# Squares moved from GpSimd to ScalarE, and two running sums made one GpSimd addition

**Profiler page.** How to read it: one execution, slowest core, us unless ns; L and a number is a source line. 1 busy time by engine, 2 the same in 40 slices (tenths; PEclk the granted TensorE clock), 3 DMA queues, 4 the chain that set the end, 5 groups by cost and what they waited for, 6 DMA issues and landing times. The chain is left out here.

```text
span 3025.5 us, 157519 instructions
## 1 busy us (share of the span) xinstructions
PE 2683.5 (89%) x64345; PEld 2408.9 (80%) x64345; DVE 2270.3 (75%) x3787; ACT 1501.4 (50%) x2220; POOL 1717.0 (57%) x2324
## 2 busy tenths in 40 slices
PE   7879999898898988988989899888889999859999
PEld 3368888887888887888888788888788888849998
DVE  8967777776777777777777677777677777738888
ACT  4445555554555555555555455555455555513332
POOL 2046776766766766666666677666667777620000
PEclk9979999999999999999999999999999999979999
DMA  6547777777777777777777778777777878738777
GB/s 248 214 136 221 226 230 222 226 216 220 214 223 219 228 222 227 203 223 213 224 215 218 206 220 226 217 217 220 207 222 218 231 223 228 223 97 223 220 220 198
DMA packets 629667, 650.76 MB, mean 215 GB/s; under 512 B 46560, under 2 KB 461220, under 8 KB 625064
## 3 DMA queue, kind: packets, MB, share of 16 engines
q1 hardware_dynamic: 483496, 569.16, 63.6%
q10 hardware_dynamic: 145664, 73.41, 9.8%
HBM read 188.34 MB, written 152.06 MB: 113 GB/s over the span
## 5 line engine op out<-in xcount | busy, mean ns | idle before, releaser
L849 DVE TENSOR_TENSOR v_s<-ps_v,v_s 128x768 f16<-128x768 f32 x768 | 734.2, 956 | 469.7 <-ACT v_s L764 457.6
L764 ACT ACTIVATE v_s<-ps_v 128x768 f16<-128x768 f32 x768 | 622.0, 810 | 864.6 <-PE ps_v L662 854.6
L696 PE MATMUL ps_y<-band,vt 117*64 117x45 f16 (+1 forms) x40960 | 885.0, 205 | 179.9 <-issue 142.4
L696 PEld LDWEIGHTS ps_y<-band,vt 117*64 117x64 f16 x40960 | 816.6, 117 | 261.9 <-issue 208.4
L662 PE MATMUL ps_v<-wv_h,xn 128*128 128x128 f16 x9216 | 929.7, 222 | 45.2 <-issue 26.4
L662 PE MATMUL ps_v<-wv_l,xn 128*128 128x128 f16 x4608 | 834.2, 222 | 9.1 <-issue 9.1
L905 POOL TENSOR_TENSOR an<-e,ri 128x648 f32<-128x648 f32 x256 | 483.4, 1888 | 618.3 <-issue 335.1
L662 PEld LDWEIGHTS ps_v<-wv_h,xn 128*128 128x128 f16 x9216 | 749.6, 99 | 86.2 <-issue 35.7
L662 PEld LDWEIGHTS ps_v<-wv_l,xn 128*128 128x128 f16 x4608 | 458.7, 100 | 29.4 <-issue 8.2
L918 POOL TENSOR_TENSOR a_s<-an,a_s 128x648 f16<-128x648 f32 x256 | 376.3, 1470 | 112.2 <-ACT a_s L797 105.6
L672 PE MATMUL ps_l<-wq_h,xn 128*128 128x324 f16 x1024 | 303.6, 309 | 30.7 <-issue 13.0
(11 more groups left out here) (199 smaller groups left out, 2937.4 us busy)
## 6 DMA issues: line engine op xcount, KB each, us to landing
vt<-v_s SPq DMA_DIRECT2D x1024, 234.0 KB
a_scratch<-a_s SPq DMA_DIRECT2D x128, 648.0 KB, 6.1
vt<-v_s SPq DMA_DIRECT2D x256, 216.0 KB
band<-a_scratch SPq DMA_DIRECT2D x896, 50.6 KB
band<-a_scratch ACTq DMA_DIRECT2D x768, 50.6 KB
xc<-in_x SPq DMA_DIRECT2D x32, 1024.0 KB, 4.8
x_in<-in_x SPq DMA_DIRECT2D x256, 128.0 KB, 4.6
x_scratch<-x_s ACTq DMA_DIRECT2D x256, 128.0 KB, 4.3
```

The source lines that it names most:

```text
L696: last = pe.matmul(o[:, col:col + hi - lo, r:r + 3], vt[0:KT, slot // 2, t, row, 64 * h:64 * h + 64], win[:, h, l, lo:hi, :], start=tile = ...
L764: act.activation(vp[:, :, :, 0, :], ps_v[(u + g) % 2][:, 0:768].rearrange("p (q h d) -> p q h d", q=3, d=HD), ACT.Copy).then_inc(vhi_done, 1)
L849: dve.tensor_tensor(vp[:, :, :, 1, :], ps_v[(u + g) % 2][:, 0:768].rearrange("p (q h d) -> p q h d", q=3, d=HD), vp[:, :, :, 0, :], ALU.su ...
```

**Starting point.**

| quantity | before |
| --- | --- |
| time, median of 3 | 3043.47 us (3041.99 to 3054.46) |
| profiled execution | 3027.19 us, span 3025.5 us |
| TensorE busy | 2683.5 us, 89% of the span |
| VectorE busy | 2270.3 us, 75% |
| GpSimd busy | 1717.0 us, 57% |
| ScalarE busy | 1501.4 us, 50% |
| mean granted TensorE clock | 0.97 |

**Task.**

```python
def _csa(x, w_qkv, w_v, w_proj):            # layer 0, on _gn(x)
    att = softmax(einsum('bhwc,oc->bhwo', x, w_qkv) * scale)     # 9x9 weights, 4 heads
    v = einsum('pij,bnpj->bnpi', w_v, patches)                   # 9 neighbours
    out = einsum('bhnpq,bhnqd->bhnpd', att, v)
    ...                                                          # folded back over 3x3
    return einsum('bhwc,oc->bhwo', y, w_proj)

def _gn(v, G=32, eps=1e-5):
    m = jnp.mean(g, axis=(1, 2, 4), keepdims=True)
    s = jnp.var(g, axis=(1, 2, 4), keepdims=True)
    return ((g - m) / jnp.sqrt(s + eps)).reshape(v.shape)

x = x + _L0_conv_ref(_gn(x), ...)           # x is (4, 128, 128, 128); this sum is "x1" below
x = x + _L1_conv_ref(_gn(x), ...)           # binary convolution; its norms need sums of x1 and x1**2
```

**Change tried.**

`x1_s` gets a second half, into which ScalarE writes the squares of x1 at the end of its step, behind the start of x1's store. GpSimd no longer multiplies or adds twice: one addition of 512 elements a partition adds x1 and its square to `acc`. It stands between the rows' low part and the copies of the ends. The first of the two copies of the ends becomes an addition of zeros.

```diff
-        acc_sum = sb("acc_sum", [P, B, 256], F32)
-        acc_sq = sb("acc_sq", [P, B, 256], F32)
+        acc = sb("acc", [P, B, 2, 256], F32)
...
-                x1_s = sb("x1_s", [P, 4, 2, C], F32, c)
-                x1_sq = sb("x1_sq", [P, 256], F32, c)
+                x1_s = sb("x1_s", [P, 4, 2, 2, C], F32, c)
...
                             if valid(i, u, -6):                    # ScalarE, end of its step
                                 act.wait_ge(x1_done, s - 5)
-                                act.dma_start(x1_d[...], x1_s[:, slot]).then_inc(s_st[slot], 16)
+                                act.dma_start(x1_d[...], x1_s[:, slot, 0]).then_inc(s_st[slot], 16)
+                                after(act, stat_done, s - 9)
+                                act.activation(x1_s[:, slot, 1], x1_s[:, slot, 0], ACT.Square).then_inc(sq_done, 1)
...
-                            if valid(i, u, -7):                    # GpSimd, between an and a_s
-                                pool.tensor_tensor(sq_p, sq_p, x1_sq[:], ALU.add).then_inc(stat_done, 1)
...
                                 pool.tensor_copy(rows[:, 0, :, TILES:TILES + W], xv).then_inc(xhi_done, 1)
+                            if valid(i, u, -7):
+                                pool.wait_ge(sq_done, s - 6)
+                                after(pool, stat_done, s - 7)
+                            if valid(i, u, 2):
                                 pool.wait_ge(xhi_done, s + 3)
                                 pool.tensor_tensor(rows[:, 1, :, TILES:TILES + W], xv, rows[:, 0, :, TILES:TILES + W],
                                                    ALU.subtract).then_inc(xlo_done, 1)
+                            if valid(i, u, -7):
+                                slot, it = place(i, u, -7)
+                                acc_p = acc[:, bass.ds(it // IPI, 1)].rearrange("p a k c -> p (a k c)")
+                                pool.tensor_tensor(acc_p, acc_p, x1_s[:, slot].rearrange("p k r c -> p (k r c)"), ALU.add).then_inc(stat_done, 1)
+                            if valid(i, u, 2):
                                 pool.wait_ge(xlo_done, s + 3)
-                            if valid(i, u, -6):
-                                ...
-                                pool.tensor_tensor(x1_sq[:], x1p, x1p, ALU.mult).then_inc(sq_done, 1)
-                            if valid(i, u, 2):
-                                pool.tensor_copy(rows[:, :, :, 0:TILES - 1], rows[:, :, :, W + 1:W + TILES]).then_inc(ends_done, 1)
+                                pool.tensor_tensor(rows[:, :, :, 0:TILES - 1], rows[:, :, :, W + 1:W + TILES], zeros[:],
+                                                   ALU.add).then_inc(ends_done, 1)
                                 pool.tensor_copy(rows[:, :, :, W + TILES + 1:XW], rows[:, :, :, TILES:2 * TILES - 1]).then_inc(ends_done, 1)
-                            if valid(i, u, -6):
-                                pool.tensor_tensor(sum_p, sum_p, x1p, ALU.add).then_inc(sq_done, 1)
```

More of the change, by code:

```diff
@@ L238, in build_kernel @@
             spread = sb("spread", [P, JT, TILES], F32, l0)
+            zeros = sb("zeros", [P, 2, 2, TILES - 1], F16, l0)
             carry = sb("carry", [P, 2, 2, 256], F32, l0)
@@ L331, in _ @@
                         pool.memset(carry[:], 0.0).then_inc(s_cst, 1)
-                        pool.memset(acc_sum[:], 0.0).then_inc(s_cst, 1)
-                        pool.memset(acc_sq[:], 0.0).then_inc(s_cst, 1)
+                        pool.memset(zeros[:], 0.0).then_inc(s_cst, 1)
+                        pool.memset(acc[:], 0.0).then_inc(s_cst, 1)
                         pool.memset(band[:, 0].bitcast(U32), 0).then_inc(s_cst, 1)
@@ L806, in step @@
                                 act.wait_ge(x1_done, s - 5)
-                                act.dma_start(x1_d[bass.ds(2 * s - 12, 2)].rearrange("r w c -> w r c"), x1_s[:, slot]).then_inc(s_st[slot], 16)
+                                act.dma_start(x1_d[bass.ds(2 * s - 12, 2)].rearrange("r w c -> w r c"), x1_s[:, slot, 0]).then_inc(s_st[slot], 16)
+                                after(act, stat_done, s - 9)
+                                act.activation(x1_s[:, slot, 1].rearrange("p r c -> p (r c)"),
+                                               x1_s[:, slot, 0].rearrange("p r c -> p (r c)"), ACT.Square).then_inc(sq_done, 1)
                         run_steps(act, step)
@@ L869, in step @@
                                 after(dve, stat_done, s - 9)
-                                dve.tensor_tensor(x1_s[:, slot].rearrange("p r c -> p (r c)"), ps_m[:, 0:256],
+                                dve.tensor_tensor(x1_s[:, slot, 0].rearrange("p r c -> p (r c)"), ps_m[:, 0:256],
                                                   x_keep[:, bass.ds(it % XR, 1), slot].rearrange("p a r c -> p (a r c)"), ALU.add).then_inc(x1_done, 1)
@@ L896, in step @@
                             s = 4 * i + u
-                            if valid(i, u, -7):
[L898 to L901, removed]
                             if valid(i, u, 0):
@@ L924, in step @@
                                                    ALU.subtract).then_inc(xlo_done, 1)
-                                pool.wait_ge(xlo_done, s + 3)
-                            if valid(i, u, -6):
[L927 to L932, removed]
-                                pool.tensor_tensor(x1_sq[:], x1p, x1p, ALU.mult).then_inc(sq_done, 1)
-                            if valid(i, u, 2):
-                                pool.tensor_copy(rows[:, :, :, 0:TILES - 1], rows[:, :, :, W + 1:W + TILES]).then_inc(ends_done, 1)
+                            if valid(i, u, -7):
[3 more added lines that the diff above has]
+                            if valid(i, u, 2):
+                                pool.wait_ge(xlo_done, s + 3)
+                                pool.tensor_tensor(rows[:, :, :, 0:TILES - 1], rows[:, :, :, W + 1:W + TILES], zeros[:],
+                                                   ALU.add).then_inc(ends_done, 1)
                                 pool.tensor_copy(rows[:, :, :, W + TILES + 1:XW], rows[:, :, :, TILES:2 * TILES - 1]).then_inc(ends_done, 1)
-                            if valid(i, u, -6):
-                                pool.tensor_tensor(sum_p, sum_p, x1p, ALU.add).then_inc(sq_done, 1)
                         run_steps(pool, step)
@@ L945, in build_kernel @@
         sign2 = sb("sign2", [P, 2], F32)
-        norm_params(nc, "d", B, NPIX, float(H * W), EPS_GN, [acc_sum[:, :, 0:C], acc_sum[:, :, C:2 * C]],
-                    [acc_sq[:, :, 0:C], acc_sq[:, :, C:2 * C]], ones, group, gn_scale[:], gn_bias[:],
+        norm_params(nc, "d", B, NPIX, float(H * W), EPS_GN, [acc[:, :, 0, 0:C], acc[:, :, 0, C:2 * C]],
+                    [acc[:, :, 1, 0:C], acc[:, :, 1, C:2 * C]], ones, group, gn_scale[:], gn_bias[:],
                     (gam[:], bet[:], EPS_BN, theta[:], sign2[:]))
```

**Outcome.** The kernel now needs 1.0% more time.

The changed kernel takes 3065.18 us (median of 19 runs), the kernel before 3035.44 us (19 runs, among them the three that the prediction had): the ratio is 1.0103, with a 95% interval of 1.0083 to 1.0124. The change makes the kernel slower by 1.0%. Its profiled execution has a span of 3059.9 us.

A forecast was written before the change was run, and what follows sets the result against it. The prediction took TensorE, busy for 89% of the span, to bound layer 0's loop. Later row ends cost 23 to 38 us, halved to about 17 us on 3043 us: 3060 us, range 3035 to 3085 us.

The forecast's parts named there:

- TensorE bounds the loop and GpSimd's busy time does not: Layer 0's loop: TensorE is busy for 89% of the span; GpSimd idles 2.5 us a step ahead of the attention product.
- GpSimd's addition between the two attention operations hid behind a wait for ScalarE's high half of the attention: GpSimd's attention: the low half still waited 0.4 us in the mean, so removing the addition brings nothing forward.
- the ends of the rows, which GpSimd copies for TensorE's value products, come about 0.5 us later: Behind the rows' low part: the ends stand behind an addition of 1.3 us, coming about 0.5 us later each step.
- The estimate of 1.3 us for the long addition: GpSimd's addition of 512 elements: put between 0.73 us for 256 elements and 1.47 us for 648.
- this costs about 17 us, by waits of TensorE for the ends,: TensorE's waits for the ends: 18% to 30% of 256 steps at 0.5 us, 23 to 38 us, halved to about 17.
- the square before the first value eviction pushes VectorE's chain: ScalarE: 0.41 us more each step before the first value eviction; in one step in two VectorE's chain slides up to 0.4 us.
- The predicted 3060 us: Whole kernel: forecast time, about 17 us more, range 3035 to 3085 us; chance 0.44 for slower by over 0.5%.
- The way to the other side: TensorE's waits for the ends are absorbed wholly by its other gaps; time stays at 3043 us; no separate chance given.

**Why the direction came out, and the reason did not.**

The main cause is not in the operations that the change moves. It is the buffer of zeros, 72 bytes a partition, that the change allocates ahead of the loop's other buffers. It pushes four buffers that the DMAs of the loop read or write (`x_in`, `x1_s`, `v_s`, `a_s`) to 96 bytes past a multiple of 256 bytes; they started at multiples before. The original kernel with this unused buffer and no other edit took 3057.7 us against 3036.98 us, a ratio of 1.0079 (1.005 to 1.0107). The full change with that buffer enlarged to 512 bytes, which keeps the old remainders, took 3025.72 us, a ratio of 0.997 (0.9942 to 0.9997), where the change as made has 1.0103. So the placement costs about 0.8% by itself and, by 1.0103 / 0.997, about 1.3% in the change. A third pair, the change with its GpSimd addition moved behind the ends, gives 0.9%: 1.008 (1.0057 to 1.0103) with the small buffer and 0.9991 (0.9963 to 1.0019) with the large one.

The engines' own instructions did not get slower by the new addresses: with the unused buffer alone VectorE's value addition took 956 ns in both kernels, ScalarE's value eviction 810 ns and GpSimd's attention product 1889 ns. What got slower is DMA packets. For the stores of x1, whose packets of 512 bytes are read out of `x1_s`, the mean packet in 200 to 2600 us took 29.0 ns in the original kernel, 31.7 to 32.1 ns in the changed kernel and in all four others with the small buffer, and 29.0 to 29.1 ns in the two with the 512-byte buffer. Not every packet got longer: the median is 27 ns in all of them, but 80% of these packets took exactly that in the original, 65% with the unused buffer alone, and 80% in the change with the 512-byte buffer. The band packets of 576 bytes, whose own target had not moved, took 40.4 ns in the original and 41.4 to 42.5 ns with the small buffer. The other moved buffers show far less than a tenth: with the unused buffer alone, loads into `x_in` (512 bytes) went from 32.4 to 32.8 ns, packets of 2048 bytes read from `v_s` from 109.2 to 110.9 ns, and packets of 5184 bytes read from `a_s` did not slow (213.9 and 213.1 ns).

The DMA engines are busy for 77% of the loop. TensorE's longest named waits there, in the original and with the small buffer, are for the bands: the attention weights, which go to DRAM and come back spread over partitions for the product with the values. Those waits were 29.1 us in the original, 42.7 us after the change, 44.4 us with the unused buffer alone and 17.6 us for the change with the 512-byte buffer. The waits named in the profile are a part of the loss only. The group of matmuls that holds the first ones of each band product had, in those four kernels in this order and over 200 to 2600 us, 94.2, 110.8, 120.2 and 76.3 us of idle time of every kind before it:

```profile
L696 PE MATMUL ps_y<-band,vt 117*64 117x39 f16 x7888 | 230.8, 201 | 94.2 <-issue 64.3 <-DMA band<-a_scratch 29.1
L695 PE MATMUL ps_y<-band,vt 117*64 117x39 f16 x7792 | 227.4, 201 | 110.8 <-issue 67.4 <-DMA band<-a_scratch 42.7
L697 PE MATMUL ps_y<-band,vt 117*64 117x39 f16 x7808 | 228.8, 201 | 120.2 <-issue 75.2 <-DMA band<-a_scratch 44.4
L695 PE MATMUL ps_y<-band,vt 117*64 117x39 f16 x7888 | 231.1, 201 | 76.3 <-issue 58.3 <-DMA band<-a_scratch 17.6
```

That the placement costs the time is shown by the runs. That it does so through the packets and the waits for the bands is what the traces suggest; no run took the packets apart from the placement. TensorE's clock moved along: in those four traces the lower of its two levels, 1.2 GHz, held for 99.0, 122.9, 119.5 and 92.2 us of the same stretch. Whether that carries a part of the loss, or only follows TensorE's longer gaps, is not separated.

The Trainium skill, in "DMA: Bandwidth & Descriptors", section "How a descriptor splits into AXI transactions", states that a transaction must start at a 256-byte boundary and that a descriptor which does not start at one fetches unused bytes that cost beats of 32 bytes. By that rule 512 bytes read from 96 bytes past a boundary take 19 beats instead of 16, an estimate of 1.19 times. The traces agree in the direction of the mean, with 32.0 ns against 29.0 ns, 1.10 times, but not in its form, as the median stays at 27 ns.

Point by point:

- **That TensorE bounds the loop and GpSimd's busy time does not** held only in its second half. The change takes 180 us of work off GpSimd and brought 0.3% with the placement put right (0.9942 to 0.9997). But the statement left out the DMA chain through DRAM, which ends TensorE's longest named waits (42.7 us after the change).
- **That GpSimd's addition between the two attention operations hid behind a wait for ScalarE's high half of the attention** was right: without it the low half waited 118.2 us in the stretch from 1000 to 2000 us instead of 40.6 us, and the addition had taken 74.9 us there.
- **That the ends of the rows, which GpSimd copies for TensorE's value products, come about 0.5 us later** was right in size: from the end of the rows' low part to the second copy's end, 1.14 us before and 1.60 us after in the mean. The estimate of 1.3 us for the long addition measured 1.27 us.
- **That this costs about 17 us, by waits of TensorE for the ends,** is the step that failed. The waits did grow, by 20.1 us in 2400 us of the loop, where the prediction had 23 to 38 us for them and halved that for what TensorE hides. But no cost of them shows: with the addition moved behind the ends they fell to 2.7 us and the kernel still took 3062.14 us (1.008, 1.0057 to 1.0103). With the placement put right, the kernel with 47.0 us of such waits had 0.997 (0.9942 to 0.9997) and the one with 5.0 us had 0.9991 (0.9963 to 1.0019); even the far ends of these intervals leave the first only 0.34%, about 10 us, above the second. The step took a wait that TensorE shows for a wait that costs. The totals fit a wait for the ends that is made up at a later wait for bands, of which those two kernels have 17.6 us and 26.3 us; step by step this was not followed.
- **That the square before the first value eviction pushes VectorE's chain** did not show in the time. Without it the kernel with the later ends had 1.0071 (1.0044 to 1.0097), and with it 1.0103 (1.0083 to 1.0124), which overlap; with the sooner ends it had 1.008 both ways.
- **The predicted 3060 us** is near the measured 3065.18 us by luck. It stands for 17 us more on a median of three of 3043.47 us, and the change took 30 us more than the 3035.44 us of 19 runs. A cost that was not on the list, the placement, had the sign of the one that was; without it the same change took 3025.72 us, below the range from 3035 us on.
- **The way to the other side**, the waits absorbed by TensorE's other gaps and no loss of time, fits what happened to those waits: with the placement put right the kernel was not slower. Through which gaps they were made up is not shown.

Left open: which of the moved buffers costs most, and which remainder is the one that matters. The aligned runs kept the remainder of 512, which keeps those of 64 and of 256 too. That the enlarged buffer makes the change faster than the original, by 0.3% with an interval that ends at 0.9997, is close to no difference.

**What to carry to other kernels.**

A new buffer is a change of its own: when DMAs read and write buffers that are allocated behind it, compare the start of each, modulo 256 or 512, before and after, and give a small helper buffer a padded size or a place at the end. (The padded size was tried here, the place at the end was not.) Where a diff adds a buffer and several unrelated undoings all leave the same loss, run the old kernel with the allocation alone. A wait that the main engine shows is a cost only if nothing later in the same loop would have held the engine anyway, so take it away once before building on it.

**What the runs showed of the hardware that was not expected.**

The time of a DMA packet can depend on where its side in SBUF starts: x1's store packets of 512 bytes took 29.0 ns from a multiple of 256 bytes and 31.7 to 32.1 ns from 96 bytes past one, a tenth more in the mean, while the median stayed at 27 ns. Loads of 512 bytes into a buffer moved by the same 96 bytes took only about 1% more (32.4 and 32.8 ns). In this loop, whose DMA engines are 77% busy, packets whose SBUF side had not moved took longer too (576 bytes: 40.4 ns, and 41.4 to 42.5 ns); that their slower neighbours did this was not tested. With every instruction the same but for its addresses, 0.8% of the whole time hung on the placement.
